# A decoder layer in one program: the diagonal blocks' reads in ScalarE's queue, three early transposes of the inverse, and the first expert tile's rows ahead of the seventh weight piece

## The chip, the cores and the metric

The kernel runs on one core of a Trainium2 chip. Its time is the device time of one execution in microseconds (us). A core has TensorE (PE, matmuls; PEld are its weight loads), VectorE (DVE), ScalarE (ACT), GpSimd (POOL) and SyncE (SP), which only issues transfers here. Each engine works through its own instructions in order and waits on semaphores. A DMA is issued by SP, ACT or POOL into that engine's queue and is carried out by 16 DMA engines that all queues share.

## The reference, cut to what matters

Eight sequences of 100 tokens with 512 channels pass through three layers, each with a residual: a gated delta rule with 16 heads, a cross attention to 722 context tokens, and a mixture of 8 experts of which each token uses two.

```python
q = l2norm(silu(conv(silu(x @ Wq.T + bq))))      # k alike; v without the norm
a, bgate = sigmoid(x @ Wa.T + ba), sigmoid(x @ Wb.T + bb)
def step(S, inp):                                # one token, one head, S is 32x32
    S_new = a*S - a*b*outer(S @ k, k) + b*outer(v, k)
    return S_new, q @ S_new
x = x + O @ Wo.T + bo                            # layer 1
x = x + softmax(ln(x) @ ctx.T * scale + mask*NEG) @ ctx          # layer 2
n = rmsnorm(ln(x)); top2 = top_k(softmax(n @ router.T), 2)       # layer 3
x = x + ln(x) + alpha * sum_e w_e * (silu(gate_e(n)) * up_e(n)) @ down_e
```

The kernel does not step through the tokens. It turns the recurrence of a head into a triangular system over its 100 tokens, whose matrix is made of decays and of products of keys, inverts the diagonal blocks of that matrix, and solves with matmuls.

## The kernel before, in words

**Blocks.** Called b (0 to 7) below is one of the eight sequences. The tokens are cut into three blocks of 32, 32 and 36 (`BLK`). The inverses of the 3 diagonal blocks of all 8 x 16 heads are computed side by side: partition p holds head p of 128, and `MI[p, s, a]` is column s of its inverses.

**Stage 1, matrices of the system (77 to 155 us of the profile).** For each b, four steps. SP loads `EB` (`decay_rows`, L295): the gates of b from `Ad` in DRAM, copied to 100 partitions. DVE turns it into products of decays by a scan (`decays`, L1071), which counts `e_done`. SP writes it to `Ed` in DRAM (`decays_out`, L308), counted by `ed_out`. PE forms the key products (L611), and DVE multiplies them by the decays into `BB` (L1105), counted by `bb_done`. SP writes the three row blocks of `BB` to `Bd` (L318, `bd_out`) and reads the diagonal blocks back with heads on partitions (`diagonal_blocks`, L304, into `DG`, `dg_in`); these reads have rows of 128 and 144 bytes. There are three `EB` buffers, so the load for b+3 waits until the write of b's is complete. DVE's order is: `BB` of b, scan of b+2, `BB` of b+1, and so on. The key products of b+1 need `BB` of b done, since both use the same banks. Between them PE computes the projections of values and queries, one or two groups of eight instructions for each b, and ACT evacuates these with a SiLU (L874).

**Stage 2, inverses (155 to 211 us).** When all of `DG` has landed, DVE eliminates columns 0 to 30 of all three blocks (L1122, L1123, semaphore `mi_col`), and POOL the four further columns of the last block in step with it, and then its rows 31 to 34 (L463, L465, `mi_tail`). Beside it PE convolves values and queries (`convolve`; taps as diagonal matrices, which POOL and ACT write), and ACT evacuates into `vT` and `qT`. PE then transposes `vT` (L638), and `MI` in nine steps of four columns (L650); ACT copies each step into `MT` (L920). Before these copies ACT squares the queries (L915), and DVE adds the squares after its last column (L1128).

**Stage 3, eight sequences through layers 1 and 2 and the routing (211 to 507 us).** It starts with matmuls on `MT` and `Vt` and needs all nine steps of `MT`.

**Stage 4, experts (507 us to the end).** Weights come in 12 pieces for each expert (8 of gate and up, `GU`; 4 of down, `DN`) through four slots `ST`. For each piece ACT makes the high part (`weights_high`, L941) and DVE the low part (`weights_low`, L1155), which counts `lo_done` and so frees the slot: SP issues piece n when piece n-4 has its low part. Piece 6 of the first expert also waits for the routed rows (`xg_scat`). Each tile of 128 routed rows is transposed by PE (`tile_transposed`, L779) and split into `XTH` by ACT (`rows_high`) and `XTL` by DVE (`rows_low`, L1150); the tile's first product waits for `XTL` (`xt_lo`). In all there are 18 tiles; the first experts have one tile each.

Of the kernel before, what the change touches and what calls it, by code (L numbers as in the profile page):

```python
# [21 lines left out]
ACT = mybir.ActivationFunctionType  # L22
# [21 lines left out]
def decoder_layer(nc, x, ctx, ctxT, mask, WqT, WkT, WvT, bqkv, WabT, bab, conv, WoT, bo, norm_w, WrT, GU, DN, alpha, out):  # L44
# [34 lines left out]
    with ExitStack() as stack:  # L79
# [189 lines left out]
        def diag_cols(rows, i):  # L269

            return rows[:, i * H * 32:(i * 32 + BLK[i][2]) * H].rearrange("r (h s) -> r h s", h=H)

        block = stack.enter_context(nc.Block())


        @block.sync
        def _(sp):
# [22 lines left out]

            def diagonal_blocks(b, blocks):
                sp.wait_ge(S(f"bd_out{b % 2}"), 16 * NB * (b // 2 + 1))
                for i, s0, w in blocks:
                    sp.dma_start(DG[b * H:(b + 1) * H, i, 0:w, 0:w], diag_block(b, i, s0, w)).then_inc(S("dg_in"), 16)  # L304

            def decays_out(b):
                sp.wait_ge(S("e_done"), b + 1)
                sp.dma_start(Ed[b], EB[b % NE][:].rearrange("r (h t) -> r h t", h=H)).then_inc(S(f"ed_out{b % NE}"), 16)  # L308

            for b in range(B):  # L310
                if b + 1 < B:
                    decays_out(b)
                sp.wait_ge(S("bb_done"), b + 1)
                if b + NE < B:
                    sp.wait_ge(S(f"ed_out{b % NE}"), 16 * (b // NE + 1))
                    decay_rows(b + NE)
                for i, s0, w in BLK:
                    sp.dma_start(Bd[b, s0:s0 + w, H * s0:], BB[b % 2][s0:s0 + w, H * s0:]).then_inc(S(f"bd_out{b % 2}"), 16)  # L318
                if b:
                    diagonal_blocks(b - 1, BLK)  # L320
            diagonal_blocks(B - 1, BLK[0:2])
            decays_out(B - 1)
            sp.wait_ge(S("dg_in"), 16 * NB * B)
# [222 lines left out]
        def _(pe):  # L546
# [69 lines left out]

            def convolve(n, buf, banks):
                for c in range(KC):
                    pe.wait_ge(S("cq_set" if n else "cw_set"), (c + 1) * TAPS)
                    for hf in (0, 1):  # L620
                        pe.wait_ge(S("pj_ev"), 16 if n else max(8, 13 + 2 * c + hf) if c < 2 else 16)
                        if n:
                            pe.wait_ge(S("bb_done"), B)
                        if c >= 2:
                            pe.wait_ge(S("cv_act"), 8 * n + 2 * c + hf - 3)
                        for j in range(TAPS):
                            last = mm(banks[(2 * c + hf) % 4][:, 0:HALF], tap_mats[n][c][:, j, :],
                                      buf[:, c, hf * HB:(hf + 1) * HB, j:j + T], j == 0, j == TAPS - 1)
                        last.then_inc(S("cv_pe"), 1)

            convolve(0, PBv, PS[0:4])
            convolve(1, PBq, PS[4:8])
            pe.wait_ge(S("cv_act"), 8)
            for b in range(B):
                if b >= 2:
                    pe.wait_ge(S("vt_ev"), b - 1)
                for c in range(KC):
                    last = pe.transpose(PS[2 + b % 2][0:T, c * P:(c + 1) * P], vT[:, c, b, :], ident[:])  # L638
                last.then_inc(S("vt_pe"), 1)

            pe.wait_ge(S("cv_act"), 16)
            for n in range(MT_STEPS):
                if n >= 2:
                    pe.wait_ge(S("mt_ev"), n - 1)
                for s in range(4 * n, 4 * n + 4):
                    if s < 32:
                        pe.wait_ge(S("mi_col"), max(s, 1))
                    else:
                        pe.wait_ge(S("mi_tail"), s)
                    last = pe.transpose(PS[4 + n % 2][0:T, (s % 4) * P:(s % 4 + 1) * P], MI[:, s, :], ident[:])  # L650
                last.then_inc(S("mt_pe"), 1)
            pe.wait_ge(S("mt_ev"), MT_STEPS)
            pe.wait_ge(S("vt_ev"), B)

            def query_norms():
                pe.wait_ge(S("sq_sum"), KC - 1)
                for b in range(B):
                    last = mm(PS[7][0:T, b:b + 1], SQq[:, 0, b, :], ones[:, 0:1], True, True)
                last.then_inc(S("ns_pe"), 1)
# [172 lines left out]
        def _(act):  # L832
# [44 lines left out]

            def convolved(n, t, banks):
                for c in range(KC):
                    for hf in (0, 1):  # L880
# [17 lines left out]
            act.activation(k_nrm[:], k_sq[:], ACT.Sqrt).then_inc(S("kn_act"), 1)  # L898
            values_and_queries(range(V_FIRST, 16))
            act.wait_ge(S(f"bd_out{(B - 1) % 2}"), 16 * NB * B // 2)  # L900
            i, s0, w = BLK[-1]
            act.dma_start(DG[(B - 1) * H:, i, 0:w, 0:w], diag_block(B - 1, i, s0, w)).then_inc(S("dg_in"), 16)
            act.wait_ge(S("bd_out0"), 16 * NB * B // 2)
            for c in range(KC):
                for j in range(TAPS):
                    act.activation(tap_mats[1][c][:, j, :], ident[:], ACT.Copy, scale=w_conv[:, 1, c, j:j + 1]).then_inc(S("cq_set"), 1)
            convolved(0, vT, PS[0:4])
            convolved(1, qT, PS[4:8])
            for b in range(B):
                act.wait_ge(S("vt_pe"), b + 1)  # L910
                act.activation(Vt[:, b, :], PS[2 + b % 2][0:T, :], ACT.Copy, scale=k_nrm[:, b:b + 1]).then_inc(S("vt_ev"), 1)

            for c in range(KC):
                act.wait_ge(S("cv_act"), 8 + 2 * c + 2)
                act.activation(SQq[:, c], qT[:, c], ACT.Square).then_inc(S("sq_act"), 1)  # L915
            for n in range(NE):
                act.wait_ge(S(f"ed_out{n}"), 16 * len(range(n, B, NE)))
            for n in range(MT_STEPS):
                act.wait_ge(S("mt_pe"), n + 1)
                act.activation(MT[:, :, 4 * n:4 * n + 4].rearrange("t b s -> t s b"),  # L920
                               PS[4 + n % 2][0:T, :].rearrange("t (s b) -> t s b", s=4), ACT.Copy).then_inc(S("mt_ev"), 1)

# [99 lines left out]
            act.wait_ge(S("xy_done"), B)  # L1022
            for n in range(EARLY, 8):
                weights_high(0, n)
            rows_high(1)
            for n in range(8, PIECES):
                weights_high(0, n)
# [12 lines left out]
        def _(dve):  # L1040
# [76 lines left out]
            for r in range(31):  # L1117
# [142 lines left out]
            dve.tensor_copy(tab[:], r_tab[:, 0, :]).then_inc(S("nt_set"), 1)  # L1260
            for n in range(2, EARLY):
                weights_low(0, n)

# [31 lines left out]
            dve.wait_ge(S("xy_done"), B)  # L1295
            for n in range(EARLY, 8):
                weights_low(0, n)
            rows_low(1)
            for n in range(8, PIECES):
                weights_low(0, n)  # L1300
# [41 lines left out]
```

## Time and profile before

| | us |
|---|---|
| median of 3 runs (986.95 to 991.32) | 989.83 |
| profiled execution, its own time | 992.75 |
| its span, first to last instruction | 991.1 |
| PE busy | 859.6 (87%) |
| DVE busy | 516.7 (52%) |
| ACT busy | 345.2 (35%) |
| POOL busy | 254.8 (26%) |

The profiled execution took 2.92 us more than the median of the others, and 1.65 us more than its own span. Busy shares are means over four different stages; what limits a stage is read from the rows of that stage further down. PE's busy time is also not PE at its peak, since its clock is granted: 0.904 of full speed in the mean.

### The profile page before, as it was taken

The numbers are of one execution on the slowest core, as the hardware profiler recorded it, in microseconds if no ns is written. First come the engines' busy times: TensorE is split into PE (matmuls) and PEld (weight loads), VectorE is DVE, ScalarE is ACT, GpSimd is POOL, SyncE is SP. The second block draws the span as 40 slices with busy tenths as digits, with TensorE's granted clock in tenths as the row PEclk, the third lists the DMA queues.
The fourth block names the chain that finished last, engine by engine and source line by source line (L and its number), as shares of the span: only waits on it lengthen the run. The fifth ranks groups of instructions, "written<-read, shape, count | busy, mean of one in ns | idle before, by whom it ended". The sixth has DMA issues, their size and how long they took to land.

```text
span 991.1 us, 15168 instructions
## 1 busy us (share of the span) xinstructions
PE 859.6 (87%) x5664; PEld 660.4 (67%) x5664; DVE 516.7 (52%) x899; ACT 345.2 (35%) x560; POOL 254.8 (26%) x357
## 2 busy tenths in 40 slices
PE   5977569968899989998519899999999999999995
PEld 2544335555465455654318789989989899998984
DVE  4688547932244554545578762562464622247371
ACT  3341003351232323323447641451444411135351
POOL 0233506980012201221230421312212121121221
PEclk9999769955788897889659999999999999999998
DMA  6715689945254535634259881381382811128360
GB/s 197 259 42 146 148 186 292 300 134 164 78 170 124 168 127 166 183 106 145 80 193 300 308 287 43 99 291 43 95 287 89 280 63 34 32 69 277 99 206 20
DMA packets 84242, 156.82 MB, mean 158 GB/s; under 512 B 20606, under 2 KB 53374, under 8 KB 84186
## 3 DMA queue, kind: packets, MB, share of 16 engines
q1 hardware_dynamic: 76794, 140.95, 45.0%
q0 software_dynamic: 5936, 14.95, 4.9%
q8 instruction: 34, 0.56, 0.2%
q10 hardware_dynamic: 1456, 0.18, 0.1%
q14 instruction: 22, 0.18, 0.1%
HBM read 125.49 MB, written 33.45 MB: 160 GB/s over the span
## 4 chain that ended last, share of the span: by engine, by line
PE 59%; DVE 14%; DMA 13%; ACT 6%; issue 6%; SPq 1%; POOLq 0%; POOL 0%; DVEq 0%; ACTq 0%
PE PS L548 54%; DMA ST<-in_GU 6%; DMA Ed<-EB 3%; DVE GWL L1155 3%; ACT GWH L941 2%; DMA out<-YS,g_idx 1%; DVE kT L1078 1%; PE PS L804 1%; DMA XG<-XGd 1%; DVE EB L1071 1%; PE PS L735 1%; DVE BB L1105 1%; ACT TR L932 1%; DVE EE L1224 1%; DMA ST<-in_DN 1%
## 5 line engine op out<-in xcount | busy, mean ns | idle before, releaser
L548 PE MATMUL PS<-GWH,XTH 128*128 128x384 f32 (+1 forms) x576 | 189.9, 330 | 12.8 <-DVE XTL L1150 10.6
L548 PE MATMUL PS<-GWH,XTL 128*128 128x384 f32 (+1 forms) x576 | 186.2, 323 | 0.0
L548 PE MATMUL PS<-GWL,XTH 128*128 128x384 f32 (+1 forms) x576 | 185.8, 322 | 0.0
L548 PEld LDWEIGHTS PS<-GWH,XTH 128*128 128x128 f32 x576 | 109.3, 190 | 16.6 <-issue 16.2
L1155 DVE TENSOR_TENSOR GWL<-ST,GWH 128x1536 fp32r<-128x1536 f32 (+1 forms) x64 | 102.1, 1622 | 18.8 <-ACT GWH L941 18.6
L548 PEld LDWEIGHTS PS<-GWL,XTH 128*128 128x128 f32 x576 | 109.3, 190 | 0.4
L548 PEld LDWEIGHTS PS<-GWH,XTL 128*128 128x128 f32 x576 | 109.0, 189 | 0.0
L1279 DVE TENSOR_TENSOR HH<-HH,PS 128x384 f32<-128x384 f32 x72 | 37.3, 518 | 126.4 <-ACT HH L1002 125.8
L1002 ACT ACTIVATE HH<-PS 128x384 f32<-128x384 f32 x72 | 33.2, 462 | 184.8 <-PE PS L548 179.8
L941 ACT ACTIVATE GWH<-ST 128x1536 fp32r<-128x1536 f32 (+1 forms) x64 | 86.4, 1378 | 28.4 <-DMA ST<-in_GU 28.0
L538 POOL DMA_INDIRECT out<-YS,g_idx x18 | 28.3, 1574 | 242.2 <-DVE YS L1290 242.2
L548 PE MATMUL PS<-DWH,HTH 128*128 128x512 f32 x198 | 81.4, 411 | 4.1 <-DVE HTL L1272 4.1
L548 PE MATMUL PS<-DWH,HTL 128*128 128x512 f32 x198 | 77.5, 392 | 0.0
L548 PE MATMUL PS<-DWL,HTH 128*128 128x512 f32 x198 | 77.4, 391 | 0.0
L480 POOL DMA_INDIRECT XGd<-XN,gi x16 | 19.2, 1201 | 159.5 <-DVE XN L1186 157.1
L1272 DVE TENSOR_TENSOR HTL<-PS,HTH 128x384 fp32r<-128x384 f32 x72 | 37.3, 518 | 37.8 <-ACT HTH L1018 37.6
L1155 DVE TENSOR_TENSOR DWL<-ST,DWH 128x1536 fp32r<-128x1536 f32 (+1 forms) x32 | 50.1, 1621 | 7.4 <-ACT DWH L941 7.3
L941 ACT ACTIVATE DWH<-ST 128x1536 fp32r<-128x1536 f32 (+1 forms) x32 | 42.2, 1372 | 30.9 <-PE PS L548 27.5
L548 PE MATMUL PS<-CT,TR 128*100 128x361 f32 x128 | 51.9, 548 | 0.6 <-ACT TR L932 0.6
L548 PE MATMUL PS<-Wo,TR 128*100 128x512 f32 x64 | 47.0, 902 | 5.0 <-ACT TR L932 5.0
L1018 ACT ACTIVATE HTH<-PS 128x384 fp32r<-128x384 f32 x72 | 33.1, 460 | 42.0 <-PE PS L804 42.0
L548 PEld LDWEIGHTS PS<-DWH,HTH 128*128 128x128 f32 x198 | 37.2, 188 | 14.1 <-DVE HTL L1272 7.6
(220 smaller groups left out, 1403.3 us busy)
## 6 DMA issues: line engine op xcount, KB each, us to landing
ST<-in_GU SPq DMA_DIRECT2D x48, 768.0 KB, 6.7
ST<-in_DN SPq DMA_DIRECT2D x24, 768.0 KB, 6.0
XGd<-ZR SPq DMA_DIRECT2D x38, 390.0 KB, 10.8
CT<-in_ctxT SPq DMA_DIRECT2D x8, 1444.0 KB, 7.0
CN<-in_ctx SPq DMA_DIRECT2D x8, 1280.0 KB
ST<-in_GU SPq DMA_DIRECT2D x16, 512.0 KB, 5.2
EB<-Ad SPq DMA_DIRECT2D x8, 625.0 KB
Ed<-EB SPq DMA_DIRECT2D x8, 625.0 KB
```

The source lines that it names most:

```text
L480: pool.indirect_dma_start(XGd[:, :], bass.IndirectOffsetOnAxis(gi[:, b, c:c + 1], 0), XN[:, b, :], None)\
L538: pool.indirect_dma_start(out_rows[:, :], bass.IndirectOffsetOnAxis(g_idx[:, 0:1], 0), YS[:, :], None, bounds_check=NTOK - 1, oob_is_err=F ...
L548: return pe.matmul(o, l, r, start=start, stop=stop)
L735: last = pe.matmul(bank(a, g)[0:T, k * T:(k + 1) * T], TR[a % 2][32 * g:32 * g + 32, k, :], qT[32 * g:32 * g + 32, k, a, :], start=True, s ...
L804: last = pe.transpose(PS[4 + c % 2][:, j * P:(j + 1) * P], HH[c % 2][:, j * P:(j + 1) * P], ident[:])
L932: act.activation(dst[:], src[:, 0:KC * T].rearrange("p (k t) -> p k t", k=KC), ACT.Copy).then_inc(S(sem), 1)
L941: act.activation(hi, raw, ACT.Copy).then_inc(S("hi_done"), 1)
L1002: act.activation(HH[c % 2][:, 0:w], PS[2 * (c % 2)][:, 0:w], ACT.Silu).then_inc(S("silu_done"), 1)
L1018: act.activation(HTH[:, o // P:(o + w) // P, :], PS[4 + c % 2][:, 0:w].rearrange("p (j t) -> p j t", t=P), ACT.Copy).then_inc(S("ht_hi"), 1)
L1155: tt(lo, raw, hi.bitcast(F32), ALU.subtract).then_inc(S("lo_done"), 1)
L1272: tt(HTL[:, o // P:(o + w) // P, :], PS[4 + c % 2][:, 0:w].rearrange("p (j t) -> p j t", t=P), HTH[:, o // P:(o + w) // P, :].bitcast(F32) ...
L1279: tt(HH[c % 2][:, 0:w], HH[c % 2][:, 0:w], PS[2 * (c % 2) + 1][:, 0:w], ALU.mult).then_inc(S("h_done"), 1)
```

## The change

There are three parts.

**1. Order and queues of stage 1.** SP writes the decays of b = 0 and b = 1 out before its loop. In the loop it writes `BB` of b as soon as it is done, then loads the decays of b+3, then writes those of b+2. The reads of the diagonal blocks go into ACT's queue, those of b-1 ahead of ACT's evacuations for b. Only the first two blocks of the last sequence stay with SP.

**2. Order of stage 2.** The first three of the nine transposing steps of `MI` stand between the second and third channel chunk of the query convolution, in banks 0 and 1; ACT copies them there. ACT squares the queries between steps 5 and 6. DVE adds the squares only when POOL has finished its last row.

**3. Start of stage 4.** ACT's `rows_high(1)` stands ahead of the high part of piece 6 (the seventh), and DVE's `rows_low(1)` ahead of the low part of piece 3.

```diff
@@ SP @@
-            for b in range(B):
-                if b + 1 < B:
-                    decays_out(b)
+            decays_out(0)
+            decays_out(1)
+            for b in range(B):
                 sp.wait_ge(S("bb_done"), b + 1)
+                for i, s0, w in BLK:
+                    sp.dma_start(Bd[b, s0:s0 + w, H * s0:], BB[b % 2][s0:s0 + w, H * s0:]).then_inc(S(f"bd_out{b % 2}"), 16)
                 if b + NE < B:
                     sp.wait_ge(S(f"ed_out{b % NE}"), 16 * (b // NE + 1))
                     decay_rows(b + NE)
-                for i, s0, w in BLK:
-                    sp.dma_start(Bd[b, s0:s0 + w, H * s0:], BB[b % 2][s0:s0 + w, H * s0:]).then_inc(S(f"bd_out{b % 2}"), 16)
-                if b:
-                    diagonal_blocks(b - 1, BLK)
-            diagonal_blocks(B - 1, BLK[0:2])
-            decays_out(B - 1)
+                if b + 2 < B:
+                    decays_out(b + 2)
+            sp.wait_ge(S(f"bd_out{(B - 1) % 2}"), 16 * NB * B // 2)
+            diagonal_blocks(sp, B - 1, BLK[0:2])
@@ PE @@
-            convolve(0, PBv, PS[0:4])
-            convolve(1, PBq, PS[4:8])
+            convolve(0, PBv, PS[0:4], range(KC))
+            convolve(1, PBq, PS[4:8], (0, 1))
             pe.wait_ge(S("cv_act"), 8)
+            inverses_transposed(range(0, 3))
+            convolve(1, PBq, PS[4:8], (2, 3))
...
+            inverses_transposed(range(3, MT_STEPS))
@@ ACT @@
-            values_and_queries(range(V_FIRST, 16))
+            done = V_FIRST
+            for b in range(B):
+                if b:
+                    act.wait_ge(S(f"bd_out{(b - 1) % 2}"), 16 * NB * ((b - 1) // 2 + 1))
+                    diagonal_blocks(act, b - 1, BLK)
+                upto = V_FIRST + (16 - V_FIRST) * (b + 1) // B
+                values_and_queries(range(done, upto))
+                done = upto
...
-            for n in range(EARLY, 8):
+            for n in range(EARLY, SLOTS + 2):
                 weights_high(0, n)
             rows_high(1)
-            for n in range(8, PIECES):
+            for n in range(SLOTS + 2, PIECES):
                 weights_high(0, n)
@@ DVE @@
+            dve.wait_ge(S("mi_tail"), LAST - 1)
             dve.wait_ge(S("sq_act"), KC)
...
-            for n in range(2, EARLY):
-                weights_low(0, n)
...
-            for n in range(EARLY, 8):
-                weights_low(0, n)
+            weights_low(0, 2)
             rows_low(1)
-            for n in range(8, PIECES):
+            for n in range(3, PIECES):
                 weights_low(0, n)
```

SP's row of instructions in stage 1, for two sequences in the middle (EB_95 to EB_97 are the three decay buffers, BB_100 and BB_101 the two product buffers). Before:

```order
L295 DMA EB_96<-Ad 100x1600
L318 DMA Bd<-BB_101 32x1600
L318 DMA Bd<-BB_101 32x1088
L318 DMA Bd<-BB_101 36x576
L304 DMA DG<-Bd 16x32x32 x2
L304 DMA DG<-Bd 16x36x36
L308 DMA Ed<-EB_97 100x1600
L295 DMA EB_97<-Ad 100x1600
```

Now:

```order
L314 DMA Bd<-BB_101 32x1600
L314 DMA Bd<-BB_101 32x1088
L314 DMA Bd<-BB_101 36x576
L299 DMA EB_96<-Ad 100x1600
L307 DMA Ed<-EB_95 100x1600
L314 DMA Bd<-BB_100 32x1600
L314 DMA Bd<-BB_100 32x1088
L314 DMA Bd<-BB_100 36x576
```

The load of a buffer no longer stands directly behind the write of that same buffer, and the `DG` reads have left the row.

DVE's row at the start of stage 4 (ST_150 to ST_153 are the four slots). Before:

```order
L1260 CAST tab<-r_tab 100x22
L1155 TENSOR_TENSOR GWL_159<-ST_152,GWH_158 128x1536
L1155 TENSOR_TENSOR GWL_161<-ST_153,GWH_160 128x1536
L1155 TENSOR_TENSOR GWL_163<-ST_150,GWH_162 128x1536
L1155 TENSOR_TENSOR GWL_165<-ST_151,GWH_164 128x1536
L1155 TENSOR_TENSOR GWL_167<-ST_152,GWH_166 128x1024
L1155 TENSOR_TENSOR GWL_169<-ST_153,GWH_168 128x1024
L1150 TENSOR_TENSOR XTL<-PS,XTH 128x512
```

Now:

```order
L1277 CAST tab<-r_tab 100x22
L1172 TENSOR_TENSOR GWL_159<-ST_152,GWH_158 128x1536
L1167 TENSOR_TENSOR XTL<-PS,XTH 128x512
L1172 TENSOR_TENSOR GWL_161<-ST_153,GWH_160 128x1536
L1172 TENSOR_TENSOR GWL_163<-ST_150,GWH_162 128x1536
L1172 TENSOR_TENSOR GWL_165<-ST_151,GWH_164 128x1536
L1172 TENSOR_TENSOR GWL_167<-ST_152,GWH_166 128x1024
```

`XTL` has moved ahead of the low parts of pieces 3 to 7.

## Rows read from the trace of the kernel before

**Rows 1.** Windows by stage: from:to, length, busy us, clock, DMA share, GB/s

```profile
77.40:154.70 77.30, 54.37 (x331) 31.75 (x332) 43.10 (x90) 11.04 (x27) 23.84 (x20) 0.80 0.74 163
154.70:210.90 56.20, 49.69 (x179) 29.23 (x177) 48.91 (x66) 25.26 (x39) 49.86 (x73) 0.90 0.81 276
507.00:578.40 71.40, 53.73 (x289) 47.15 (x288) 55.33 (x51) 43.11 (x47) 17.24 (x21) 0.90 0.90 303
578.40:991.00 412.60, 397.57 (x2304) 368.94 (x2304) 185.24 (x225) 145.78 (x208) 91.82 (x177) 0.99 0.41 133
```

**Rows 2.** Timeline, SP's queue, stage 1: start us, us, issue

```profile
100.82 0.29 SPq L295 DMA_DIRECT2D EB<-Ad  x1
...
102.58 1.95 SPq L304 DMA_DIRECT2D DG<-Bd  x3
104.57 0.51 SPq L308 DMA_DIRECT2D Ed<-EB  x1
113.48 0.29 SPq L295 DMA_DIRECT2D EB<-Ad  x1
```

**Rows 3.** Timeline, DVE, stage 1

```profile
80.84 3.23 DVE L1105 SCALAR_TENSOR_TENSOR BB<-PS,k_inv,EB 100x128 f32<-100x128 f32 x12
...
107.40 3.49 DVE L1071 TENSOR_TENSOR_SCAN EB<-EB,DI 100x1600 f32<-100x1600 f32 x1 [6.94 <-issue]
...
135.93 3.23 DVE L1105 SCALAR_TENSOR_TENSOR BB<-PS,k_inv,EB 100x128 f32<-100x128 f32 x12
140.96 3.26 DVE L1105 SCALAR_TENSOR_TENSOR BB<-PS,k_inv,EB 100x128 f32<-100x128 f32 x12 [1.80 <-PE PS L611]
```

**Rows 4.** Windows within stage 1

```profile
79.40:86.40 7.00, 7.00 (x49) 3.92 (x48) 6.96 (x14) 1.20 (x2) 2.86 (x1) 0.91 0.65 208
...
112.90:114.90 2.00, 0.80 (x20) 0.81 (x23) 1.14 (x5) 0.00 (x0) 2.00 (x3) 0.50 0.27 51
115.00:125.20 10.20, 7.57 (x36) 4.12 (x31) 5.77 (x11) 1.19 (x2) 10.20 (x14) 0.83 0.77 173
...
127.40:154.40 27.00, 20.50 (x86) 11.46 (x79) 9.90 (x25) 5.97 (x18) 0.00 (x0) 0.73 0.91 180
```

**Rows 5.** Timeline, all engines, ends of stages 1 and 2

```profile
148.62 21.66 PE L548 MATMUL PS<-PBv,CWv 128*128 128x400 f32 x64
...
154.71 0.20 POOL L463 TENSOR_TENSOR TT<-MI,DG 128x4 f32<-128x4 f32 x1 [28.48 <-DMA DG<-Bd]
...
197.68 3.14 ACT L915 ACTIVATE SQq<-qT 128x800 f32<-128x800 f32 x4
...
210.92 1.91 PE L548 MATMUL PS<-Vt,MT 32*32 32x32 f32 x32 [1.17 <-ACT MT L920]
```

**Rows 6.** Timeline, POOL and DVE, end of the inverses

```profile
202.21 0.43 POOL L465 TENSOR_TENSOR MI<-MI,TT 128x124 f32<-128x124 f32 x1
202.28 3.48 DVE L1128 TENSOR_TENSOR SQq<-SQq 128x800 f32<-128x800 f32 x3
202.71 1.02 POOL L463 TENSOR_TENSOR TT<-MI,DG 128x128 f32<-128x128 f32 x1
...
207.76 0.26 POOL L465 TENSOR_TENSOR MI<-MI,TT 128x35 f32<-128x35 f32 x1
```

**Rows 7.** Timeline, start of stage 4

```profile
505.34 6.76 DVE L1155 TENSOR_TENSOR GWL<-ST,GWH 128x1536 fp32r<-128x1536 f32 x4
506.04 1.09 PE L779 MATMUL PS<-ident,XG 128*128 128x128 f32 x4 [10.48 <-DMA XG<-XGd]
...
516.93 0.68 DVE L1150 TENSOR_TENSOR XTL<-PS,XTH 128x512 fp32r<-128x512 f32 x1
...
517.75 0.68 PE L548 MATMUL PS<-GWH,XTH 128*128 128x384 f32 x1 [10.62 <-DVE XTL L1150]
```

**Rows 8.** Chain that ended last, from 507 us: start us, us, what

```profile
512.12 6.86 DMA ST<-in_DN
...
522.31 7.02 DMA ST<-in_GU
```

More of the change, by code:

```diff
@@ L271, in diag_cols, with diagonal_blocks @@
             return rows[:, i * H * 32:(i * 32 + BLK[i][2]) * H].rearrange("r (h s) -> r h s", h=H)
+        def diagonal_blocks(eng, b, blocks):
+            for i, s0, w in blocks:
+                eng.dma_start(DG[b * H:(b + 1) * H, i, 0:w, 0:w], diag_block(b, i, s0, w)).then_inc(S("dg_in"), 16)
         block = stack.enter_context(nc.Block())
@@ L299, in _ @@
             zero_rows(range(Z_EARLY))
[L301 to L304, printed above, removed]
             def decays_out(b):
@@ L615, in _, with convolve @@
                 done = upto
-            def convolve(n, buf, banks):
-                for c in range(KC):
+            def convolve(n, buf, banks, chunks):
+                for c in chunks:
                     pe.wait_ge(S("cq_set" if n else "cw_set"), (c + 1) * TAPS)
@@ L629, in convolve, with inverses_transposed @@
                         last.then_inc(S("cv_pe"), 1)
-            convolve(0, PBv, PS[0:4])
-            convolve(1, PBq, PS[4:8])
+            def inverses_transposed(steps):
+                for n in steps:
+                    if n >= 2:
+                        pe.wait_ge(S("mt_ev"), n - 1)
+                    for s in range(4 * n, 4 * n + 4):
+                        if s < 32:
+                            pe.wait_ge(S("mi_col"), max(s, 1))
+                        else:
+                            pe.wait_ge(S("mi_tail"), s)
+                        last = pe.transpose(PS[n % 2][0:T, (s % 4) * P:(s % 4 + 1) * P], MI[:, s, :], ident[:])
+                    last.then_inc(S("mt_pe"), 1)
+            convolve(0, PBv, PS[0:4], range(KC))
+            convolve(1, PBq, PS[4:8], (0, 1))
             pe.wait_ge(S("cv_act"), 8)
+            inverses_transposed(range(0, 3))
+            convolve(1, PBq, PS[4:8], (2, 3))
             for b in range(B):
@@ L639, in _ @@
                 last.then_inc(S("vt_pe"), 1)
[L641 to L651, printed above, removed]
+            inverses_transposed(range(3, MT_STEPS))
             pe.wait_ge(S("mt_ev"), MT_STEPS)
@@ L656, in query_norms @@
                 pe.wait_ge(S("sq_sum"), KC - 1)
+                pe.wait_ge(S("cv_act"), 16)
                 for b in range(B):
@@ L876, in values_and_queries, with convolved @@
                                    bias=b_qkv[:, w, c:c + 1]).then_inc(S("pj_ev"), 1)
-            def convolved(n, t, banks):
-                for c in range(KC):
+            def convolved(n, t, banks, chunks):
+                for c in chunks:
                     for hf in (0, 1):
@@ L898, in _ @@
             act.activation(k_nrm[:], k_sq[:], ACT.Sqrt).then_inc(S("kn_act"), 1)
-            values_and_queries(range(V_FIRST, 16))
+            done = V_FIRST
[6 more added lines that the diff above has]
+                done = upto
             act.wait_ge(S(f"bd_out{(B - 1) % 2}"), 16 * NB * B // 2)
-            i, s0, w = BLK[-1]
-            act.dma_start(DG[(B - 1) * H:, i, 0:w, 0:w], diag_block(B - 1, i, s0, w)).then_inc(S("dg_in"), 16)
+            diagonal_blocks(act, B - 1, BLK[2:])
             act.wait_ge(S("bd_out0"), 16 * NB * B // 2)
@@ L906, in _, with inverses @@
                     act.activation(tap_mats[1][c][:, j, :], ident[:], ACT.Copy, scale=w_conv[:, 1, c, j:j + 1]).then_inc(S("cq_set"), 1)
-            convolved(0, vT, PS[0:4])
-            convolved(1, qT, PS[4:8])
+            def inverses(steps):
+                for n in steps:
+                    act.wait_ge(S("mt_pe"), n + 1)
+                    act.activation(MT[:, :, 4 * n:4 * n + 4].rearrange("t b s -> t s b"),
+                                   PS[n % 2][0:T, :].rearrange("t (s b) -> t s b", s=4), ACT.Copy).then_inc(S("mt_ev"), 1)
+            convolved(0, vT, PS[0:4], range(KC))
+            convolved(1, qT, PS[4:8], (0, 1))
+            for n in range(NE):
+                act.wait_ge(S(f"ed_out{n}"), 16 * len(range(n, B, NE)))
+            inverses(range(0, 3))
+            convolved(1, qT, PS[4:8], (2, 3))
             for b in range(B):
@@ L911, in _ @@
                 act.activation(Vt[:, b, :], PS[2 + b % 2][0:T, :], ACT.Copy, scale=k_nrm[:, b:b + 1]).then_inc(S("vt_ev"), 1)
+            inverses(range(3, 6))
             for c in range(KC):
@@ L915, in _ @@
                 act.activation(SQq[:, c], qT[:, c], ACT.Square).then_inc(S("sq_act"), 1)
[L916 to L921, printed above, removed]
+            inverses(range(6, MT_STEPS))
             def bank(b, n):
```

## The prediction

> **What bounds the kernel now.** I read the windows by stage first. PE is busy 397.6 of 412.6 us in the last stretch, but only 54.4 of 77.3 us in stage 1, while the 16 DMA engines have a share of 0.74 there; at the start of the experts, from 507 to 578 us, their share is 0.90 and PE waits [rows 1]. The change touches stage 1, stage 2 and that start, so the rest of the argument is three questions: what ends a round in stage 1, what ends stage 2, and what the first expert tile waits for.
>
> Stage 1 goes in rounds of 12.66 us, from one load of `EB` to the next (100.82 to 113.48) [rows 2]. SP's queue shows why. The decays' write is issued at 104.57, behind the `DG` reads, and the next load waits for it to land: 8.9 us. The load in turn holds up DVE, whose scan starts 6.6 us after the load's issue, having waited 6.94 us [rows 2, 3]. DVE's own work in a round is 3.23 + 3.49 = 6.7 us. So it is a chain of two transfers, one behind the other.
>
> In stage 2 the `MT` steps must be through before stage 3 starts at 210.92. Two chains reach that point. POOL starts with the last `DG` block at 154.71 and ends at 208.02 [rows 5, 6]. PE and ACT go from the convolutions, which start at 148.62, through the transposes of the values, the squares (3.14 us from 197.68) and the nine steps [rows 5].
>
> **Part 1, stage 1.** The load for b+3 now waits for a write issued two rounds earlier, so that wait goes. What is late next? Call T the end of `BB` in a round. SP issues three `Bd` writes (between the rows at 100.82 and 102.58 there are 1.76 us for the load and these three, so about 1.5) and then the load, which is usable 6.6 us later: T + 8.1. It is needed one round later. Two rounds therefore take at least 8.1 + 6.7 = 14.8 us, 7.4 each, if the transfers are as quick as now. They will not be: the same bytes come in less time. I take 8.4. From the end of `BB` for b = 1 (84.07) to that of b = 6 there are five rounds: 84.1 + 42 = 126.1, against 139.16 now [rows 3]. Bounds: 6.7 (DVE alone, 117.6) and 12.66 (nothing won).
>
> The stage ends with the last `DG` block, and there capacity decides. Stage 1 holds 0.74 x 77.3 = 57.2 us of all 16 engines [rows 1]. The write of b = 1 leaves it for the quiet time before 77 us, but that of b = 7, now issued after all reads, comes in ahead of them, so the work is the same. A dip as at 112.9 (share 0.27) stands between a write's landing and the next load's first bytes; there are four such [rows 4]. Without them, and with a second queue filling in, I take the share of the last 27 us, 0.91 [rows 4]. First bytes come at about 79.4, so 79.4 + 57.2 / 0.91 = 142.3, and 2 us for the landing of the last reads and their issue behind a landed write: 144.3, against 154.7. Bounds: the share of a present round without its dip, 0.77, gives 153.7 [rows 4]; DVE alone (84.1 + 6 x 6.7 = 124.3, and the 10.4 us that now lie between 144.22 and the last block) gives 134.7 [rows 3, 5].
>
> ACT now waits for each `Bd` write before it evacuates. Behind that wait stand one or two evacuations, then PE's projections; PE needs a bank four groups later, which is more than a round. A `DG` issue costs ACT 1.95 us in a round [rows 2], and ACT is busy 11 of 77 us [rows 1]. I cost it at nothing; it would cost from a wait of about two rounds on.
>
> The Trainium skill (DMA: Bandwidth & Descriptors, "Issuing engines are not separate DMA queues") says that starting transfers from several engines only saves issue time, since all share 16 engines. By it the second queue brings nothing beyond SP's 1.95 us in a round. I follow it as far as capacity goes: the gain above is from waits and dips.
>
> **Part 2, stage 2.** POOL's last rows are slowed while DVE adds squares: the product at 202.71 takes 1.02 us where the operation before it took 0.43 [rows 6]. Three are so long (about 0.6 each too much); with DVE waiting they go back: 1.9 us. POOL's chain becomes 53.3 - 1.9 = 51.4 us, then 2.9 us as now for the last step (208.02 to 210.92): 144.3 + 54.3 = 198.6.
>
> PE and ACT: 9.5 us from the end of b = 6 to the convolutions, then 62.3 us to 210.92 [rows 3, 5]. Three of nine steps leave the end, where a step takes 1.13 us (10.2 us from 200.7 to 210.9 for nine), so 3.4 us. They add to PE, between the chunks, about 2.7 us: transposes of 0.5, 0.5 and 0.5 us and one ACT copy of about 1.1 that the third waits for. So 62.3 - 0.7 = 61.6, and 126.1 + 9.5 + 61.6 = 197.2. The later of the two counts: 198.6, which is 12.3 us less than 210.9. DVE's sum of squares (3.5 us) now ends about 3.5 us after POOL and is wanted 17 us into stage 3: hidden, and it costs only if it took longer than that.
>
> **Part 3, start of the experts.** PE's 10.62 us of waiting for `XTL` looks like the prize [rows 7]. But the chain that ended last does not run through it: it runs through weight pieces, DVE's low part of piece 5 (ending 512.1), the DMA of piece 9, ACT, DVE, the DMA of the next, about 10.2 us a turn of four slots [rows 8], and PE joins it for good only at 578. DMA is at 0.90 there [rows 1]. So PE's early start is given back: its third chunk needs ACT's SiLU of the first, which stands behind the high part of piece 11. On the other side `XTL` (0.68 us) and its wait for the transposes at 507.13 and ACT's copy (0.6) now stand between the low parts of pieces 2 (ending 507.0) and 3 on DVE. That makes the low parts of 3, 4 and 5, and with them pieces 7, 8 and 9, 1.5 us late [rows 7]. Part of it is hidden by pieces queueing for full DMA engines. Bounds: 0 and +1.5; I take +1.0, nearer the row, since the chain passes exactly through piece 5.
>
> **Sum.** -12.3 + 1.0 = -11.3 us. The profiled execution's 992.75 becomes 981.5. It lay 2.9 us above the median, so for the median 989.83 - 11.3 = 978.5.
>
> **The rivals.**
> A. *Ten engines.* While only loads and writes of 100 partitions and `Bd` writes are under way, the share is 0.65, not more, for 7.0 us [rows 4]. If those transfers use ten engines only, these ten are the bound. A round without `DG` is 7.0 us of theirs, one with it 10.2 [rows 4]; eight rounds less three loads and one write of about 3 us are 81.6 - 12 = 69.6, so the last block is there at 149, stage 3 starts at 203.3, and the time is 989.8 - 7.6 + 1.0 = 983. For it speaks the 0.65; against it the 0.91 of the last 27 us, in which fewer loads run. The Trainium skill (the same page, "Why a DMA increments its semaphore by 16 and not by 1") gives it as a rule: a transfer is spread over the largest number up to 16 that divides its outer dimensions, ten for 100. The trace agrees as far as 10/16 = 0.63 goes.
> B. *Transfers stay as they are*, crowded for whatever reason, share 0.77: last block at about 152 to 153.7, the shorter tail 2.2 us: -3.5 + 1.0, 987.
> C. *The first tile pays.* If PE's wait and not the stream held the first expert, up to 9 us more: 970. Against it stands the chain [rows 8].
> D. *Slower.* PE's clock: in stage 1 the granted clock is 0.80 in the mean and 0.50 after idle stretches [rows 1, 4]. The new pause in the convolutions, or a start out of a waiting time, could let them run at 1.2 GHz. The value convolution alone is 21.66 us at full clock [rows 5], so at half clock it takes 21.7 us more; stage 3 would start at 219, and the time is 989.8 + 8 + 1 = 999. It decides from about 14 us of extra on. Against it: convolutions keep PE busy without a gap, and the clock is 0.90 over stage 2 now [rows 1].
> E. *Stage 1 goes by DVE's pace.* Last block at 138, b = 6 at 122: stage 3 at 193.3, 973.
>
> **How the numbers follow.** Forecast 0.45, A 0.25, E 0.10, B 0.10, C 0.04, D 0.06. A measurement tells about 0.5% (5 us) from no change, so faster means below 984.9: forecast, E, C, and nine tenths of A, together with a little of B: 0.83. Same: 0.11. Slower: 0.06. The forecast's own range is 975 to 982; with E and most of B the range is 972 to 987.
>
> **What would show it.** Right: rounds of 8 to 9 us between `EB` loads; `DG` complete between 141 and 148; POOL's last operations at 0.4 us; stage 3 starting near 199; at the experts, PE's first product some 9 us earlier relative to the routing but its second stretch not, and the point where PE stays busy for good about 1 us later relative to the start of stage 3. Wrong: rounds still over 11 us; ACT's evacuations holding up PE's projections; a granted clock of 0.5 during convolutions; or the time from stage 3's start to the end shorter than now by several us.

## The result, and the profile after

| | before | after |
|---|---|---|
| median, us (6 runs each) | 990.49 (986.95 to 993.5) | 977.36 (976.28 to 980.84) |
| ratio, 95% interval | | 0.9879 (0.9851 to 0.9907) |
| profiled execution, its own time | 992.75 | 977.66 |
| its span | 991.1 | 976.0 |
| mean granted clock | 0.904 | 0.911 |
| DG complete (POOL's first operation) | 154.71 | 139.41 |
| end of POOL's last row | 208.02 | 190.86 |
| stage 3 starts | 210.92 | 194.04 |
| routing table copied (`tab`) | 505.25 | 489.00 |

The change took 13.1 us off the median, where 11.3 were forecast. By the spans it is 15.1: stage 3 starts 16.9 us earlier, then 0.6 us is lost up to the table copy (295.0 against 294.3 us) and 1.1 from there to the end (487.0 against 485.9).

The windows of the changed kernel, with the columns of [rows 1]: stage 1, stage 2, stage 3, the start of the experts, the rest.

```profile
78.06:139.40 61.34, 50.81 (x330) 29.69 (x331) 43.38 (x90) 11.05 (x28) 26.66 (x20) 0.86 0.73 199
139.40:194.00 54.60, 47.23 (x179) 27.71 (x178) 48.36 (x64) 24.57 (x38) 48.26 (x72) 0.97 0.83 279
194.00:489.00 295.00, 246.49 (x2336) 150.31 (x2336) 134.09 (x389) 90.11 (x185) 55.77 (x43) 0.79 0.43 135
489.00:563.30 74.30, 58.16 (x292) 51.97 (x292) 57.11 (x52) 43.20 (x47) 16.90 (x21) 0.87 0.87 293
563.30:976.00 412.70, 397.52 (x2304) 368.96 (x2304) 185.15 (x225) 144.96 (x208) 96.84 (x177) 0.99 0.40 133
```

Stage 1 has shrunk from 77.3 to 61.3 us with the same work for PE (331 and 330 matmuls). The DMA share did not rise: 0.73 against 0.74 [rows 1]. The last stretch is what it was, 412.7 us.

SP's queue in stage 1, the issues of two sequences, and below it ACT's queue, which now has the reads (start us, time of the issue):

```profile
94.21 0.43 SPq L299 DMA_DIRECT2D EB<-Ad  x1
98.69 0.27 SPq L307 DMA_DIRECT2D Ed<-EB  x1
101.84 2.04 SPq L314 DMA_DIRECT2D Bd<-BB  x3
103.93 0.43 SPq L299 DMA_DIRECT2D EB<-Ad  x1
...
99.87 3.00 ACTq L275 DMA_DIRECT2D DG<-Bd  x3
```

From load to load it is 9.7 us here and 8.1 in the mean (79.31 to 111.56 in four rounds). The 12.66 of [rows 2] is one round of before; the mean of its four is 12.0 (loads at 77.42 and 125.57). The sum of the prediction counts another way, from the end of `BB` for b = 1 to that for b = 6, five rounds; so counted, a round takes 8.2 us now (84.7 to 125.5) and took 11.0 before (84.1 to 139.2). Rounds below are counted like this unless another count is named. The load no longer stands behind the write of its own buffer. DVE's and POOL's rows at the points that the sum used:

```profile
81.48 3.23 DVE L1121 SCALAR_TENSOR_TENSOR BB<-PS,k_inv,EB 100x128 f32<-100x128 f32 x12
...
95.17 3.49 DVE L1087 TENSOR_TENSOR_SCAN EB<-EB,DI 100x1600 f32<-100x1600 f32 x1 [2.25 <-issue]
...
122.23 3.23 DVE L1121 SCALAR_TENSOR_TENSOR BB<-PS,k_inv,EB 100x128 f32<-100x128 f32 x12
...
133.53 21.66 PE L547 MATMUL PS<-PBv,CWv 128*128 128x400 f32 x64
...
139.41 0.20 POOL L462 TENSOR_TENSOR TT<-MI,DG 128x4 f32<-128x4 f32 x1 [14.96 <-DMA DG<-Bd]
```

The longest wait of a scan is 2.25 us, where it was 6.94 [rows 3], and `BB` of b = 6 ends at 125.5 (before: 139.2). The end of stage 2:

```profile
187.41 0.40 POOL L462 TENSOR_TENSOR TT<-MI,DG 128x128 f32<-128x128 f32 x1
187.90 0.46 POOL L464 TENSOR_TENSOR MI<-MI,TT 128x128 f32<-128x128 f32 x1
190.60 0.26 POOL L464 TENSOR_TENSOR MI<-MI,TT 128x35 f32<-128x35 f32 x1
191.78 1.09 PE L639 MATMUL PS<-ident,MI 128*100 128x128 f32 x4 [3.24 <-ACT MT L920]
192.91 1.08 ACT L920 ACTIVATE MT<-PS 100x512 f32<-100x512 f32 x1 [0.26 <-PE PS L639]
194.04 1.91 PE L547 MATMUL PS<-Vt,MT 32*32 32x32 f32 x32 [1.17 <-ACT MT L920]
```

POOL's product of 128 elements is back at 0.40 us from 1.02 [rows 6], and the last transposes wait for ACT's copies, not for POOL.

The start of the experts, which answers to [rows 7]:

```profile
489.00 0.18 DVE L1277 CAST tab<-r_tab 100x22 int32<-100x22 f32 x1
489.49 1.76 DVE L1172 TENSOR_TENSOR GWL<-ST,GWH 128x1536 fp32r<-128x1536 f32 x1 [0.31 <-issue]
491.54 0.69 DVE L1167 TENSOR_TENSOR XTL<-PS,XTH 128x512 fp32r<-128x512 f32 x1 [0.29 <-ACT XTH L952]
492.15 5.08 DVE L1172 TENSOR_TENSOR GWL<-ST,GWH 128x1536 fp32r<-128x1536 f32 x3
492.38 0.68 PE L547 MATMUL PS<-GWH,XTH 128*128 128x384 f32 x1 [1.50 <-DVE XTL L1167]
```

PE's first product comes 3.4 us after the table copy, before it was 12.5. The chain that ended last still passes through the low parts and the transfers behind them (start us, us, what), and PE's products run on end from 563:

```profile
491.54 0.69 DVE XTL L1167
492.24 5.01 DVE GWL L1172 x3
497.26 6.91 DMA ST<-in_DN
504.19 1.49 ACT DWH L957
505.70 1.77 DVE DWL L1172
507.49 6.40 DMA ST<-in_GU
...
561.35 1.67 PE PS L547 x6
563.34 8.61 PE PS L547 x48
```

### The profile page after: what moved, and what is told of

The parts are those of the page before. It is cut to its first block, busy times and chain, and to the rows that moved or that the text cites. A ratio compares the mean times of both kernels' runs of the same rounds, so it can differ in the third digit from the quotient of the medians.

```text
span 976.0 us, 15164 instructions
## 1 busy us (share of the span) xinstructions
PE 858.7 (88%) x5664; PEld 660.7 (68%) x5664; DVE 519.5 (53%) x899; ACT 343.7 (35%) x560; POOL 262.6 (27%) x357
## 4 chain that ended last, share of the span: by engine, by line
PE 65%; DVE 13%; DMA 10%; ACT 6%; issue 4%; SPq 1%; POOL 0%; POOLq 0%; DVEq 0%; ACTq 0%
PE PS L547 60%; DMA ST<-in_GU 5%; DVE GWL L1172 2%; DVE BB L1121 2%; DMA EB<-Ad 2%; ACT GWH L957 2%; PE PS L808 2%; DVE kT L1094 1%; PE PS L739 1%; DMA XG<-XGd 1%; ACT TR L948 1%; SPq L314 1%; PE PS L783 1%; DVE EB L1087 1%; DVE EE L1241 1%
## 5 line engine op out<-in xcount | busy, mean ns | idle before, releaser
L1294 DVE TENSOR_TENSOR HH<-HH,PS 128x384 f32<-128x384 f32 x72 | 37.3, 518 | 126.4 <-ACT HH L1018 125.5
L547 PE MATMUL PS<-DWL,HTH 128*128 128x512 f32 x198 | 77.3, 390 | 0.0
```

The source lines that it names most:

```text
L547: return pe.matmul(o, l, r, start=start, stop=stop)
L1294: tt(HH[c % 2][:, 0:w], HH[c % 2][:, 0:w], PS[2 * (c % 2) + 1][:, 0:w], ALU.mult).then_inc(S("h_done"), 1)
```

## The experiments

The medians below stand beside runs of the kernel before on the same chip; the ratio with its interval is the measure. The trace of one execution gives the points inside. Stage 1 of before is unchanged in two kernels more (experiments 2 and 3); in these three `DG` is complete at 154.7, 153.1 and 153.1. In five kernels with the changed stage 1 (the changed kernel and experiments 1, 4, 8 and 9) it is 139.4, 138.4, 139.9, 141.8 and 138.7. So a point of one trace is good to about 2 us, and part 1 is worth about 14 of them (means 153.7 and 139.6).

### One part at a time

**Experiment 1, part 1 alone**, is before with SP's hunk of the diff and the first of ACT's.

> The kernel before with part 1 alone (order and queues of stage 1). Theory (stage 1 was a chain of two transfers, and what its end gains is kept): DG complete near 139.5 us as in the changed kernel, POOL's end 53.3 us later (its last rows still slowed), stage 3 starting at 195.5 to 197, about 14 to 15.5 us below the kernel before. Rival (the two stages' changes only work together, since PE and ACT's chain would bind): stage 3 starting at 200 or later, 11 us or less below.

Measured: 976.54, ratio 0.9894 (0.9853 to 0.9935). `DG` complete 138.4, stage 3 at 194.8, a little ahead of the expected range and 16.1 us ahead of before. Without part 2 POOL's operations beside DVE's sum are slow, as before:

```profile
186.38 1.02 POOL L462 TENSOR_TENSOR TT<-MI,DG 128x128 f32<-128x128 f32 x1
187.48 1.09 POOL L464 TENSOR_TENSOR MI<-MI,TT 128x128 f32<-128x128 f32 x1
188.65 0.98 POOL L462 TENSOR_TENSOR TT<-MI,DG 128x99 f32<-128x99 f32 x1
```

Part 1 alone cannot be told in time from the whole change.

**Experiment 2, part 2 alone**, is before with the hunks on PE, on ACT between the evacuations, and DVE's `wait_ge(S("mi_tail"), LAST - 1)`.

> The kernel before with part 2 alone (three transposing steps early, squares between, DVE's sum after POOL). Theory (with DG complete at 154.7, POOL's end and ACT's chain both shrink a little): 1.9 us off POOL's chain, about 1 to 2 us off ACT's, stage 3 starting 1 to 2 us earlier, 0.5 to 2 us in all. Rival (the steps only move, the pause in the convolutions eats it): no change within 0.5 us in the start of stage 3.

Measured: 987.85, ratio 0.999 (0.997 to 1.001). By the trace `DG` to stage 3 is 54.0 us, against 56.2 before and 56.4 in experiment 1; in the changed kernel it is 54.6. So the part gives some 2 us in the trace, as expected; the ratio cannot confirm it.

**Experiment 3, part 3 alone**, is before with the last hunks on ACT and DVE.

> The kernel before with part 3 alone (first tile's rows early). Theory (the weight stream is the chain, and its low parts are 1.5 us late): from DVE's last table copy to the point where PE stays busy for good, 74.3 us as in the changed kernel against 73.2 before: 1 to 1.5 us slower in all. Rival (the early start pays, the 1.15 us between the two traces is scatter): 73.2 us or less, no slower.

Measured: 989.72, ratio 1.0022 (0.9998 to 1.0045). PE's first product comes 3.4 us after the table copy, and the experts take 486.7 us from the copy to the end, against 485.9. No gain from PE's early start shows. This trace also shows what stage 3 needs of POOL: its last row ends at 206.5, and stage 3 starts at 208.0, 1.5 us later.

### Which half of part 1

**Experiment 5, new order, one queue.** ACT evacuates without waits, and SP reads the blocks:

```diff
+                if b:
+                    sp.wait_ge(S(f"bd_out{(b - 1) % 2}"), 16 * NB * ((b - 1) // 2 + 1))
+                    diagonal_blocks(sp, b - 1, BLK)
                 if b + 2 < B:
                     decays_out(b + 2)
```

> The changed kernel, but the diagonal blocks' reads of b-1 are issued by SP again, between the load of b+3 and the write of b+2. Theory (what counts is that the load no longer waits for a write just issued): rounds of 8 to 9.5 us, DG complete at 139 to 144, stage 3 starting less than 4 us later than in the changed kernel. Rival (the second queue makes the gain, because reads ahead of the decays' transfers in one queue delay them): rounds over 10 us, DG complete at 147 or later.

Measured: 983.64, ratio 0.9962 (0.9939 to 0.9986). `DG` complete 147.4, stage 3 at 202.6. The expectation called theory missed: stage 3 starts 8.5 us later than in the changed kernel, where less than 4 were expected, and `DG` is where the rival had it. A round takes 9.7 us (84.1 to 132.8), which neither had. SP's queue, and DVE's `BB` of b = 6:

```profile
94.62 0.33 SPq L299 DMA_DIRECT2D EB<-Ad  x1
95.00 4.04 SPq L275 DMA_DIRECT2D DG<-Bd  x3
99.08 0.90 SPq L307 DMA_DIRECT2D Ed<-EB  x1
...
129.60 3.23 DVE L1118 SCALAR_TENSOR_TENSOR BB<-PS,k_inv,EB 100x128 f32<-100x128 f32 x12
```

**Experiment 6, old order, two queues.** SP's loop is that of before without `diagonal_blocks(b - 1, BLK)`, and ACT reads the blocks as in the change.

> The changed kernel with SP's old order (load of b+3 directly behind the landing of the decays' write of b), but the diagonal blocks' reads in ACT's queue. Theory (order): the wait is still there, but the write it waits for has no reads ahead of it: issues 0.3 + 1.4 + 0.5 and 7.6 us of landing (as for the first such write, 79.2 to 86.8), rounds near 9.8 us, DG complete at 143 to 148. By the notes' rule that a second issuing engine saves issue time only: 12.66 - 1.95 = 10.7 us a round, DG complete near 149. Rival (the queue is all): rounds near 8, DG complete at 139 to 140 as in the changed kernel.

Measured: 983.43, ratio 0.9951 (0.9929 to 0.9974). `DG` complete 146.8, stage 3 at 200.1. SP's queue, and DVE's `BB` of b = 6:

```profile
98.67 0.27 SPq L299 DMA_DIRECT2D EB<-Ad  x1
100.30 0.59 SPq L307 DMA_DIRECT2D Ed<-EB  x1
...
108.74 0.27 SPq L299 DMA_DIRECT2D EB<-Ad  x1
...
128.38 3.23 DVE L1120 SCALAR_TENSOR_TENSOR BB<-PS,k_inv,EB 100x128 f32<-100x128 f32 x12
```

The load still waits for a write's landing (8.4 us from 100.30 to 108.74), and from load to load it is 10.1 us here and 10.3 in the mean of four, against 12.0 before: 1.7 less, and three reads' issue took 1.4 to 2.0 us of a round there. On the other count a round takes 9.5 us (84.0 to 131.6), against 11.0. `DG` falls in the range of the theory (order). Against the mean of the three old traces (153.7), the order alone brings `DG` 6.3 us forward and the queue alone 6.9; both together bring 14. The halves add up.

### Why the share of the DMA engines stays at 0.73

**Experiment 7, 96 and 4 rows.** The changed kernel, with each load of `EB` and each write to `Ed` cut in two:

```diff
-                sp.dma_start(EB[b % NE][:], ...partition_broadcast(T)).then_inc(S(f"ab_in{b % NE}"), 16)
+                for r0, r1 in ((0, 96), (96, T)):
+                    sp.dma_start(EB[b % NE][r0:r1], ...partition_broadcast(r1 - r0)).then_inc(S(f"ab_in{b % NE}"), 16)
```

and `Ed` alike; the waits count 32 for 16.

> The changed kernel, with each load of EB and each write to Ed issued in two parts, of 96 and of 4 rows. Rival A of the prediction (a transfer of 100 rows runs on ten engines, and these bound stage 1): with 96 rows on all 16 a load lands in 4 to 5 us instead of about 6, DVE waits less than 0.5 us before each scan, rounds go to 6.7 to 7.3, DG complete 3 to 6 us earlier than 139.4. Theory (ten engines or not, the load's path and DVE's own work set the round): loads land no more than 0.5 us sooner and DG completes within 2 us of the changed kernel; the extra issues of 0.3 us each may cost some.

Measured: 970.87, ratio 0.9824 (0.9765 to 0.9883). `DG` complete 134.6, stage 3 at 187.7. The other two kernels with 96 and 4 rows (experiments 10 and 12, below) have `DG` complete at 134.8 and 132.7. A round takes 7.2 us (84.7 to 120.6). `DG` and the rounds are where rival A had them; a load is still used 6.3 us after its issue (86.02 to 92.36), not 4 to 5, and scans wait up to 1.0 us. The window of its stage 1:

```profile
78.02:134.60 56.58, 48.12 (x335) 28.27 (x336) 43.33 (x90) 10.61 (x26) 26.64 (x20) 0.94 0.88 216
```

**Experiment 11, 50 and 50 rows**: the same with `((0, 50), (50, T))`.

> The changed kernel with each decays' transfer in two parts of 50 rows, so as many issues as with 96 and 4. Theory (what helped is that 96 rows spread over 16 engines, and 50 rows still over ten): no gain, DG complete at 138 to 142 us, rounds of 7.8 to 8.5. Rival (two parts of any size are quicker, since two transfers are under way at once): DG complete at 134 to 136 as with 96 and 4.

Measured: 977.91, ratio 0.9903 (0.987 to 0.9936). `DG` complete 140.3, stage 3 at 194.7, in line with the five kernels whose transfers are whole. Two transfers instead of one bring nothing. 96 rows and 4 bring 5 us. The packets in the traces show how many run at once. Packets of 6400 bytes are the rows of the decays' transfers, with those of the first block of `BB`. Exactly ten of them are under way at once for 27.1 us of stage 1 before, 16.4 us in the changed kernel and 20.4 us with 50 and 50 rows, and 16 or more for 1.8 to 3.0 us. With 96 and 4 rows it is ten for 1.5 us, and 16 or more for 15.4. The share goes from 0.73 to 0.88 with them, but to 0.81 with 50 and 50 as well (78.0 to 140.2), where nothing is won by it: the time tells the two apart, the share does not.

DVE's queue of the 96-row kernel shows that its own pace is now nearly the bound:

```profile
92.36 3.49 DVE L1089 TENSOR_TENSOR_SCAN EB<-EB,DI 100x1600 f32<-100x1600 f32 x1 [1.02 <-issue]
95.77 3.23 DVE L1123 SCALAR_TENSOR_TENSOR BB<-PS,k_inv,EB 100x128 f32<-100x128 f32 x12
99.08 3.49 DVE L1089 TENSOR_TENSOR_SCAN EB<-EB,DI 100x1600 f32<-100x1600 f32 x1
102.49 3.23 DVE L1123 SCALAR_TENSOR_TENSOR BB<-PS,k_inv,EB 100x128 f32<-100x128 f32 x12
```

From `BB` to `BB` it is 6.7 to 7.7 us; 6.7 is the sum of DVE's own two operations.

### The wait for POOL

**Experiment 8, sum early**, removes `dve.wait_ge(S("mi_tail"), LAST - 1)` from the changed kernel.

> The changed kernel without DVE's wait for POOL's last row, so the sum of squares runs as soon as the squares are there. Theory as refined (ACT's chain of copies and squares, not POOL, sets the start of stage 3; POOL has 1.6 us of room): POOL's product of 128 elements takes about 1 us again if the sum falls on it, POOL ends up to 1.9 us later, stage 3 starts less than 0.6 us later. Rival (the prediction's sum: POOL's end plus 2.9 us is the start): stage 3 starts 1.5 us or more later after DG is complete, 56 us instead of 54.6.

Measured: 978.7, ratio 0.9894 (0.9845 to 0.9942). DVE's sum is now late by itself and meets POOL's last two operations:

```profile
192.54 3.04 DVE L1144 TENSOR_TENSOR SQq<-SQq 128x800 f32<-128x800 f32 x3 [3.21 <-ACT SQq L936]
192.65 0.98 POOL L462 TENSOR_TENSOR TT<-MI,DG 128x35 f32<-128x35 f32 x1 [0.17 <-POOL MI L464]
193.71 0.96 POOL L464 TENSOR_TENSOR MI<-MI,TT 128x35 f32<-128x35 f32 x1
```

They take 0.98 and 0.96 us instead of 0.25 and 0.26, and POOL's chain 52.9 us instead of 51.5. Stage 3 still starts 54.6 us after `DG`, as in the changed kernel: the 1.4 us fall where PE and ACT were the later ones. The wait is no gain here by itself, since ACT's later squares have already moved most of the sum away.

### Part 3

Four kernels vary it. **Experiment 9, part 3 undone**, is the changed kernel with before's order at the experts. **Experiment 4, rows between**, puts `rows_low(1)` behind the low part of piece 5:

```diff
-            weights_low(0, 2)
+            for n in range(2, SLOTS + 2):
+                weights_low(0, n)
             rows_low(1)
-            for n in range(3, PIECES):
+            for n in range(SLOTS + 2, PIECES):
                 weights_low(0, n)
```

Each was also made with 96 and 4 rows: experiment 10 has the rows between, experiment 12 part 3 undone.

> The changed kernel with part 3 undone. Theory: from DVE's last table copy to the last instruction 485.0 to 486.2 us, against 486.7 to 487.0 in both kernels with part 3; the time 1 to 1.5 us below the changed kernel's. Rival (the difference so far is scatter of the stage): 486.5 us or more.

Measured: 975.11, ratio 0.9865 (0.9833 to 0.9896).

> The changed kernel, but DVE makes the low parts of pieces 2 to 5 first and XTL between those of 5 and 6, where it waits anyway. PE still starts about 5 us earlier than in the kernel before. Theory: the stream is back on its old dates, 73.2 us from the table copy to the point where PE stays busy, 1.15 us less than the changed kernel (976.2 against 977.4). Rival (what costs is ACT's early rows or the early PE start, not DVE's order): 74.3 us, no gain.

Measured: 975.08, ratio 0.9876 (0.9814 to 0.9938).

> The changed kernel with both repairs: decays' transfers in parts of 96 and 4 rows, and XTL behind the low part of piece 5. Theory (the two are in different stages, so they add): DG complete at 134 to 136 us, 485.0 to 486.2 us from the table copy to the end, about 970 us, 6 to 8 us below the changed kernel. Rival (a stage in between gives it back): stage 3 longer than 295 us, 974 us or more.

Measured: 970.62, ratio 0.9814 (0.9778 to 0.9849).

> The changed kernel with the decays' transfers in parts of 96 and 4 rows and part 3 undone. Theory: low parts of pieces 2 to 5 follow the table copy at once (through 6.9 us after it, against 8.2 in the changed kernel and 7.3 with XTL between), PE is busy for good 70.8 to 72.1 us after the table copy (over 72.3 in all kernels with part 3), DG complete at 134 to 136; 968 to 970 us, the fastest of all. Rival (part 3 costs nothing that lasts): more than 72.3 us from the table copy to PE's steady work, and no faster than with part 3.

Measured: 971.06, ratio 0.9804 (0.9779 to 0.9828).

With part 3 undone the four low parts run in one piece, and are done 6.85 us after the table copy starts (experiment 9):

```profile
487.83 0.18 DVE L1277 CAST tab<-r_tab 100x22 int32<-100x22 f32 x1
487.92 6.76 DVE L1172 TENSOR_TENSOR GWL<-ST,GWH 128x1536 fp32r<-128x1536 f32 x4
```

In the changed kernel they are done after 8.23 us (492.15 + 5.08 - 489.00): 0.4 because piece 2 now stands behind DVE's signal after the table copy, and 1.0 for `XTL`. How much of that 1.4 us lasts is less clear (in us):

| | kernels | table copy to the first row of PE's last run of products | table copy to end |
|---|---|---|---|
| part 3 | after, 3, 6, 7, 8, 11 | 72.4 to 73.9, mean 73.1 | 485.9 to 487.9 |
| none | before, 1, 2, 9, 12 | 70.8 to 72.6, mean 71.7 | 484.6 to 488.2 |
| rows between | 4, 10 | 71.8, 73.1 | 485.7, 487.3 |

Experiment 5 has part 3 too, but its chain leaves by another way there; by PE's own timeline it has 72.5 and 485.9. The means of the first column differ by 1.3 us. But the ranges overlap, and the two kernels that were to show it on the faster base missed their expectations in the trace: experiment 10 has 487.3 where 485.0 to 486.2 were expected, and experiment 12 has 72.6 where at most 72.1 was. In time the three kernels with 96 and 4 rows cannot be told apart. The expectations of experiments 3 and 4 count to PE's row of 48 products (563.34 above): experiment 3 has 74.9 us, as expected, and experiment 4 has 73.7, between its two values. Experiment 9 has 484.8 us to the end, even a little less than expected. The point of the column is that of the chain's row at 561.35 above. No kernel shows a gain from PE's early start; the ratios with part 3 (experiment 3, the changed kernel, experiment 7) are 0.001 to 0.002 above those without it (before, experiments 9 and 12), within their intervals. A lasting loss of about 1.3 us is likely and not shown.

## Why the prediction was right, step by step

- **Rounds.** 8.4 us forecast, 8.2 measured; end of b = 6 at 126.1 forecast, 125.5 measured. The load's wait was a bound, but not the only one: experiment 6 keeps it and has rounds of 9.5 us, experiment 5 is rid of it and has 9.7, with the reads' issue in the same row. The forecast needed both halves. I also took the one round of 12.66 us for the rounds in general, and so for the bound of nothing won; on the count of the sum, before has 11.0.
- **DG complete**, 144.3 forecast, 139.4 measured. This is the term that was mis-sized most, by 4.9 us. I had taken share times length as a fixed amount of work, 57.2 us of 16 engines, which the higher share of 0.91 would shorten. Measured are 0.73 x 61.3 = 44.8 us for nearly the same bytes (12.6 MB before, 12.2 now), and the share did not rise. So both numbers of the quotient were wrong, the work 12.4 us too large and the share 0.18 too high, and the two errors cancel in part: that 144.3 came within 5 us is luck. The packets of the reads (128 and 144 bytes) took 23 ns each before and 15 now, those of 6400 bytes 371 ns and 312. In the 96-row kernel it is 0.88 x 56.6 = 49.8 us for 12.2 MB. More than 16 packets are under way at once for 14.2 us of stage 1 before, so packets that wait for one another are very likely counted as busy; it is not shown packet by packet. A busy share is no measure of capacity used.
- **The second queue** was valued at SP's issue alone, 1.95 us in a round [rows 2], since it brings no capacity. With the new order and one queue a round takes 9.7 us, with two 8.2, and `DG` is complete at 147.4 and 139.4 us. So the queue is worth 1.6 us a round, within what was priced, but it is on the chain, and over the stage it makes 8 of the 14 us. I had no term of its own for it. The reads' issue itself is uneven: 1.4 to 4.0 us in SP's queue in experiment 5 (mean of six 2.5), 1.4 to 3.6 in ACT's in the changed kernel, 1.4 to 2.0 before; why is open. The Trainium skill (DMA: Bandwidth & Descriptors, "Issuing engines are not separate DMA queues") says that a second issuing engine saves only issue time. The gain of a round, 1.6 us here and 1.5 in the old order, is no more than the mean issue time; but the reads' packets also took less time each in ACT's queue (15 ns against 23 in experiment 5), so the runs do not show that issue time is all of it.
- **ACT's waits at nothing**: right. The convolutions start 8.1 us after the end of b = 6, where 9.5 were forecast, and the last `BB` waits 1.16 us for PE, where it waited 1.80 [rows 3].
- **POOL's chain**: 51.4 us forecast, 51.45 measured (139.41 to 190.86). All traces with DVE's wait in them have 51.4 to 51.5, the three without part 2 (before, experiments 1 and 3) 53.3.
- **From POOL's end to stage 3**: 2.9 us were read from before [rows 5, 6], and 1.5 to 1.7 is what it takes when the last transpose waits for POOL (experiments 3, 7 and 8). The 2.9 was the chain of PE and ACT. That term was wrong by up to 1.4 us, and hid that both chains end together.
- **PE and ACT**: 61.6 forecast, 60.5 measured (133.53 to 194.04). It sets the end: 190.9 + 1.5 = 192.4 would be POOL's.
- **Stage 3 starts** at 194.0, where 198.6 was forecast: 4.9 us from `DG` and 1.4 from the last step, less 1.6 in which PE and ACT are now the later ones (194.0 less 192.4).
- **Part 3**: +1.0 forecast; the traces give +1.1 from the table copy to the end, between the bounds. The cost on DVE was read rightly: the low parts of 3 to 5 are 1.4 us late, where 1.5 were forecast. The close total is luck: kernels with the same order at the experts differ by 2.0 to 3.6 us over this stretch. The point from which PE is alone is 1.2 us later relative to the copy (72.35 against 71.19). The third sign, no gain from the early start, came too.

Why then 13.1 and not 16 by median? Stage 3 starts 16.9 us earlier in the trace. The spans give 15.1 where the medians give 13.1, since before's profiled execution lay 2.3 us above its median (992.75 against 990.49) and that of the changed kernel 0.3. The prediction took the same 11.3 us from both. So its 978.5 is 1.1 us off by median, while its 981.5 for the profiled execution is 3.8 us off: the start of stage 3 came 4.6 us earlier than forecast, and by median the difference of 2.0 us between the two profiled executions hides part of that. The 0.6 us lost between are in stage 3, whose length changes from trace to trace (290.0 us from its start to the table copy in experiment 3, 298.1 in experiment 8).

**The rivals.** A (ten engines, 983) has the right mechanism and the wrong size. It is shown by experiment 7 against 11: spreading, not cutting, takes 5 us off. Its sum took a stretch of 10.2 us at share 0.77 as pure work of ten engines, and put `DG` 9.6 us too late; by the point above, a stretch's share is no amount of work. The Trainium skill's rule that I cited for it (the same page, "Why a DMA increments its semaphore by 16 and not by 1") held: ten packets at once with 100 rows and with 50, sixteen with 96, as counted above. B (nothing won) fell with `DG` complete at 139.4, where it had 152 to 153.7. C (the first tile pays) fell with experiment 3. D (a low clock in the convolutions) did not come: the value convolution took 21.66 us again, and the granted clock was 0.97 in stage 2. E (DVE's pace) is what experiment 7 comes near to: 970.9, where E had 973.

## What to carry to other kernels

Where two transfers alternate in a ring, look for a load that stands directly behind the write of its own buffer, and move the pair one turn apart; then take small-packet reads out of the queue that the chain runs through, since their issue there is on the chain (three reads took 1.4 to 4.0 us to issue in experiment 5). Cut a transfer of 100 rows into 96 and 4: it was worth 5 us of stage 1 here, nearly as much as either half of part 1. When a consumer is released earlier than the stream that feeds it (here PE by `XTL`), place its step behind those that free the stream's buffers, or leave it; its own early start brought nothing here.

## What the runs showed of the hardware that was not expected

- Busy time of the DMA engines is not an amount of work: 57.2, 44.8 and 49.8 us of 16 engines for 12.6, 12.2 and 12.2 MB in before, the changed kernel and experiment 7.
- Rows of 128 and 144 bytes took 23 ns each in the mean when their reads were in SP's queue with the decays' transfers (before, experiments 2, 3 and 5), and about 15 to 19 ns in ACT's.
- Issuing three reads with small rows took 1.4 to 2.0 us in SP's queue of before, 1.4 to 4.0 us in the same queue in experiment 5, and 1.4 to 3.6 us in ACT's queue of the changed kernel. No run shows what sets it.
- POOL's `tensor_tensor` takes 2.4 to 3.9 times as long beside DVE's sum of squares (0.40 to 1.02 us for 128 elements, 0.25 to 0.98 for 35), and nearly a fixed 1.0 us whatever its size. The three additions of that sum take 3.48 us on DVE, 1.16 each [rows 6].
